# Weight conversion, an output projection and two evictions moved in a two-layer decoder kernel

## The chip, the cores and the metric

The kernel runs on one core of a Trainium2 chip. The metric is the time on the device in microseconds, the median of several runs. All times here are microseconds (us) unless marked ns.

## The reference

Eight sequences of 256 tokens with 256 channels go through two layers, each of three blocks with a residual and a layer norm behind every block. Cut to what matters:

```
# layer 0
x = ln(x + rwkv(x))                      # scan over tokens, 16 heads of 16, gated, own layer norm
x = ln(x + cross_attention(x, ctx))      # 16 heads of 64, causal; Wq, Wk, Wv: 256 -> 1024; Wo: 1024 -> 256; bias bo
x = ln(x + mixture_of_experts(x))        # 2 shared + 16 routed experts of width 128, top 4, exact gelu
# layer 1
x = ln(x + (x + mamba2(x)))              # in_proj, convolution over 4 taps, scan over 8 heads of 64, norm_w, out_proj
x = ln(x + mlstm(x, ctx, ctx))           # 4 heads of 64, matrix form, per-head norm
x = ln(x + ffn(x))                       # binarized W1, W2: alpha * sign(w), width 1024, exact gelu
```

## The kernel before, in words

The eight sequences are handled two at a time: `NS = 2` samples `s` side by side, `TURNS = 4` turns. Layer 0 runs through its four turns first and writes its result to memory (`xmid`); then layer 1 takes the four turns again. Each engine has a program of its own, and semaphores join them: `Lane.mark` gives a name to a point that an engine has reached, `at` is the point that another engine waits for. Every engine runs its instructions in the order in which they are issued, so a wait holds up all that is issued behind it.

**Layer 0, one turn.** The stages are rwkv, attention and the expert stage ("moe"). The attention of the 32 units (sample, head) is a software pipeline of steps `n`. In it the outputs of the heads are turned (`turn_out(s, m)` on TensorE, evicted by `turned` on ScalarE, and in turns 1 to 3 the low half by `turned_low`, L1545, on VectorE), and the output projection `out_proj(0)` of sample 0 follows. For sample 1 the last turn, `turn_out(1, 6)`, and `out_proj(1)` stand in the expert stage.

**The expert stage** is a stream of 18 items: pairs of experts `e = 0, 2, ... 16` for each sample. TensorE issues `expert_up` of item `i`, then `expert_down` of item `i - 2`. Between them ScalarE computes the gelu (L1236) and a 16 bit high half of it (L1239, mark `ahi`), and GpSimd the low half, the difference of the two (`lows()`, L2150, mark `alo`), for which `expert_down` waits. In `lows()` GpSimd also computes shifted and mixed inputs of the next turn (`entering`). VectorE adds each expert's output, gated (L1631), to `z`. In turn 0 `expert_up(0, 0)`, `turn_out(1, 6)`, `expert_up(0, 2)`, `expert_up(0, 4)`, `out_proj(1)` and `expert_down(0, 0)` follow each other on TensorE. VectorE takes the output of `out_proj(1)` in `residual(1, ...)`, behind the shared experts of sample 0, into `z2[1]`, and computes the statistics of a norm; ScalarE (`ln_rstd(1, "ln_2")`) and VectorE finish the norm, and TensorE turns the result at item 6.

**Two 16 bit halves of the weights.** In turn 0 the attention projections and `out_proj` multiply float32 weights. In turns 1 to 3 they multiply 16 bit halves of the scaled weights in three products (`THREE`). GpSimd makes these halves in turn 0, in place, weight by weight: `halves` (up), `halfd` (down), `halfk` (Wk), `halfv` (Wv), `halfq` (Wq), `halfo` (Wo). A weight is taken in groups of four blocks of 128 columns: five instructions for a group (L2172 to L2179). Its scratch is `half`, which is the memory of `z2[1]`, so VectorE's `residual(1, ...)` waits for the mark of the last weight converted ahead of it, and the conversion of a later weight waits for sample 1's shared experts. The call of `lows()` for turn 0 stands in this loop, ahead of `halfv`.

**Layer 1** has no loops: each engine follows a list of steps written out by hand, `PE_ORDER`, `ACT_ORDER`, `DVE_ORDER`, `POOL_ORDER`; `0.in.0.2` is the step `in` of turn 0 with the arguments 0 and 2, and a turn of `-` stands for steps done once. `load` turns a sample's input (`zTa`) and evicts it to `xT`; `in` and `zg` are parts of `in_proj`, `dt` its time step columns, `conv` the silu behind the convolution; `arow` is the exponential of `A_log`; `nw` multiplies `out_proj` by `norm_w` in place (L1325), for which the first `out` step waits (`wout`); `al` is the mean of |W| on VectorE (L1763, mark `alpha`) and the sign of W on ScalarE (L1330); `al2` on TensorE is the row of W2's scales, for which VectorE prepares a diagonal (L1771). In the last turn of layer 0 ScalarE evicts `zTa` of both samples between the last two `ln_rstd(..., "ln_3")`.

The helper `take` gives a matmul the next of the PSUM banks in turn, and waits until what was in it has been read.

Of the kernel before, what the change touches and what calls it, by code (L numbers as in the profile page):

```python
# [34 lines left out]
NS = 2  # L35
TURNS = B // NS
TT = T // P
# [36 lines left out]
def steps(text):  # L74

    got = []
    for word in text.split():
        turn, step, *n = word.split(".")
        got.append((None if turn == "-" else TURNS + int(turn), step) + tuple(int(x) for x in n))
    return got  # L80
# [32 lines left out]
    3.ztc.1 3.up.1.6 3.up.1.4 3.up.1.0 3.up.1.2 3.down.1""")  # L113

ACT_ORDER = steps("""
    0.in.0.2 -.arow -.al.0 0.in.0.0 -.al.1 0.zg.1.2 -.tr.0.1.4 0.zg.0.2 0.conv.0.2 0.dt.0
    0.in.1.4 0.conv.0.0 -.tr.0.0.0 0.in.0.4 0.zg.1.0 0.conv.1.4 0.in.1.2 0.conv.0.4 0.zg.0.0 1.load.0 0.conv.1.2
    0.in.1.0 0.dt.1 0.decay.0.0 0.decay.0.3 0.decay.0.2 0.conv.1.0 1.dt.0 0.decay.0.1 -.tr.0.1.0 1.load.1
    -.tr.0.0.4 0.decay.1.0 1.dt.1 -.nw 0.sq.0.2 0.sq.0.0 0.decay.1.3 0.rms.0 1.in.0.4 0.ln4.0 1.in.0.2 1.zg.0.0
    1.conv.0.4 0.decay.1.2 0.ztb.0 1.in.0.0 1.zg.0.2 1.conv.0.2 1.conv.0.0 0.gates.0 0.sq.1.2 2.load.0  # L120
    0.decay.1.1 1.decay.0.0 1.decay.0.1 0.sq.1.0 1.decay.0.2 1.in.1.4 0.rms.1 0.cell.0.0 1.conv.1.4 1.in.1.0
    0.ln4.1 0.nrm.0 0.read.0.0 0.cell.0.1 1.decay.0.3 1.in.1.2 1.sq.0.0 1.conv.1.0 0.ztb.1 1.zg.1.0 0.read.0.1
# [122 lines left out]
def build(nc, a, out, xmid, book):  # L245
    known = book.known
    with ExitStack() as ctx:
        sems = {}

        def sb(name, shape, dt=F32):  # L250
            return ctx.enter_context(nc.sbuf_tensor(name, shape, dt))
# [28 lines left out]
        xT = [sb(f"xT{s}", [P, KC, T]) for s in range(NS)]  # L280
# [56 lines left out]
        def flat(x):  # L337
            return x.rearrange("p a b -> p (a b)") if len(x.shape) == 3 else x
# [132 lines left out]
        def lane(eng, who):  # L471
            return Lane(nc, eng, who, book, sems, ctx)

        @block.tensor
        def _(eng):
# [252 lines left out]
            def expert_up(s, e):  # L728

                eng.wait_ge(*pe.at("zT2", s, "out"))  # L730
                o = take(("up", s, e), ("up", s, e, "out"))
                for j in range(2):
                    ins = group(o[:, j * T:j * T + T],
                                [(uph[:, (e + j) * KC + k, a_, :], zm[s][:, b_, k, :])
                                 for k in range(KC) for a_, b_ in ((0, 0), (0, 1), (1, 0))])
                ins.then_inc(*pe.up(("up", s, e)))
# [22 lines left out]
            for g in range(TURNS):  # L759
# [80 lines left out]
                for i in range(len(stream) + 2):  # L840
                    if i < len(stream):
                        expert_up(*stream[i])
                    if i == 0:
                        for m in range(6, AM, 2):
                            turn_out(1, m)
                    if i == 2:
                        out_proj(1)
                    if i >= 2:
                        expert_down(*stream[i - 2])
                    if i == 6:  # L850
                        transposes(1, "zT2", z2[1], ("z2", 1))
                    if i == 8:
                        router(1)
# [147 lines left out]
            for turn, step, *n in PE_ORDER:  # L1001
# [9 lines left out]
                if step == "in":  # L1011
                    s, m = n
                    colproj(s, "xbc", win[:, :, DI:2 * DI + 2 * DS], xT[s], [("zTa", s, "out")], m, m + 2, "c")
                if step == "zg":
                    s, m = n
                    colproj(s, "zg", win[:, :, 0:DI], xT[s], [("zTa", s, "out")], m, m + 2, "b")
                if step == "dsum":
                    s = n[0]
                    eng.wait_ge(*pe.at("dA", s))
                    cumsum(s, "cs", th(sm(s, 3), MH), MH)  # L1020
                if step == "csrow":
                    s = n[0]
# [6 lines left out]
                if step == "decay":  # L1029
                    s, pr = n  # L1030
# [7 lines left out]
                if step == "out":  # L1038
                    s = n[0]
# [3 lines left out]
                if step == "ztb":  # L1043
                    s = n[0]
# [3 lines left out]
                if step == "gain":  # L1048
                    s = n[0]
                    eng.wait_ge(*pe.at("lf", s))  # L1050
                    cumsum(s, "cs2", th(sx(s, 5), LH), LH)
                if step == "rows":
                    s = n[0]
# [4 lines left out]
                if step == "cell":  # L1058
                    s, pr = n
# [7 lines left out]
                if step == "ztc":  # L1067
                    s = n[0]
# [7 lines left out]
                if step == "down":  # L1076
                    s = n[0]
# [8 lines left out]
        def _(eng):  # L1086
            act = lane(eng, "act")
            A = nc.scalar.activation

            def psv(mark):  # L1090
                return ps[:, bank(act, mark), :]

            def ln_rstd(s, key, n, e=0, kind="X"):

                _, mv_, lnv_, rstd_ = stats(kind, s)
                eng.wait_ge(*act.at(key, s, "mv"))
                A(lnv_[:, 0:n], mv_[:, 0:n, 1], ACT.Ln, bias=eps[:, e:e + 1]).then_inc(*act.up())  # L1097
                eng.wait_ge(*act.own())
                A(rstd_[:, 0:n], lnv_[:, 0:n], ACT.Exp, scale=-0.5).then_inc(*act.up((key, s, "rstd")))

            def evict(mark, dst, n=512, outmark=None, scale=1.0):
                eng.wait_ge(*act.at(*mark))
                A(dst, psv(mark)[:, 0:n], ACT.Copy, scale=scale).then_inc(*act.up(outmark or mark + ("out",)))  # L1103
# [56 lines left out]
            for g in range(TURNS):  # L1160
# [86 lines left out]
                    if i == 9:  # L1247
                        gates(1)
                nc.scalar.preload_act_table_set("natural_log_exp_and_others")
                ln_rstd(0, "ln_3", TT)  # L1250
                if g == TURNS - 1:
                    act.turn = TURNS
                    for s in range(NS):
                        evict(("zTa", s), flat(xT[s]))
                    act.turn = g
                ln_rstd(1, "ln_3", TT)
            act.turn = None

            def softplus(s, key, x, e, l):
# [57 lines left out]
            for turn, step, *n in ACT_ORDER:  # L1317
                act.turn = turn
                s = n[0] if n else None
# [82 lines left out]
        def _(eng):  # L1402
            v = lane(eng, "dve")
# [245 lines left out]
            for g in range(TURNS):  # L1649
# [68 lines left out]
                for s in range(NS):  # L1718
                    for e in range(0, NE, 2):
                        if e == 0 and s == 0:  # L1720
                            for m in range(6, AM, 2):
                                turned_low(1, m)
                            route2(0)
                        if e == 0:
                            eng.wait_ge(*v.at("shared", s))
                            V_.scalar_tensor_tensor(z[s][:, :, :],
                                                    psv(("shared", s)).rearrange("p (t c) -> p t c", t=TT),
                                                    1.0 / UPS, z2[s][:, :, :], ALU.mult, ALU.add).then_inc(
                                *v.up(("shared", s, "out")))
                        else:  # L1730
                            for j in range(2):
                                gated(s, e + j)
                        if e in (14, 16) and g < TURNS - 1:

                            eng.wait_ge(*v.at("shifted", s))
                            mixed(s, e // 2 - 7)
                            if e == 16:
                                v.mark(("mixed_x", s))
                        if s == 0:
                            if e == 0:  # L1740
                                eng.wait_ge(*v.at("halfo" if g else "halfk"))
                                residual(1, "xo", z[1][:, :, :], z2[1], "ln_2")
                            if e == 2:
                                ln_apply(1, "ln_2", z2[1], z2[1], ("z2", 1))
                            if e == 8:
                                moe_low(1)
                            if e == 12:
                                route(1)
                            if e == 14:
                                route2(1)  # L1750
                    eng.wait_ge(*v.own())
                    ln_stats(s, "ln_3", z[s])
# [248 lines left out]
            for turn, step, *n in DVE_ORDER:  # L2001
                v.turn = turn
                s = n[0] if n else None
# [59 lines left out]
        def _(eng):  # L2063
# [92 lines left out]
            for mark, w, wh, read in (  # L2156
                    ("halves", up, uph, None), ("halfd", down, dnh, None), ("halfk", wkk, wkh, ("K", NS - 1, AM - 2)),
                    ("halfv", wvv, wvh, ("Vp", NS - 1, TT - 1, 1)), ("halfq", wq, wqh, ("Q", NS - 1, AM - 2)),
                    ("halfo", woo, woh, ("xo", NS - 1))):
                if read:  # L2160
                    eng.wait_ge(*po.reached((0,) + read))
                if mark == "halfv":
                    po.turn = 0
                    po.stage("low")
                    lows()
                    po.stage("halves")
                    po.turn = None
                    eng.wait_ge(*po.reached((0, "shared", NS - 1, "out")))
                w = flat(w).rearrange("p (n e) -> p n e", e=P)
                for n in range(0, w.shape[1], 4):  # L2170
                    w4 = w[:, n:n + 4, :]
                    G.tensor_scalar(w4, w4, UPS, None, ALU.mult).then_inc(*po.up())  # L2172
                    eng.wait_ge(*po.own())
                    G.tensor_copy(half[:, 0], w4).then_inc(*po.up())
                    eng.wait_ge(*po.own())
                    G.tensor_tensor(half[:, 1], w4, half[:, 0], ALU.subtract).then_inc(*po.up())
                    eng.wait_ge(*po.own())
                    for i in range(2):
                        G.tensor_copy(wh[:, n:n + 4, i, :], half[:, i]).then_inc(*po.up())  # L2179
                    eng.wait_ge(*po.own())  # L2180
                po.mark(mark)
# [7 lines left out]
            for turn, step, *n in POOL_ORDER:  # L2189
# [5 lines left out]
                if step == "ztc":  # L2195
                    s = n[0]
# [217 lines left out]
```

## Time and profile before

| | us |
|---|---|
| runs, median (lowest to highest) | 1180.75 (1179.8 to 1181.03) |
| the profiled execution, its own time | 1180.75 |
| its span | 1178.9 |
| TensorE matmuls busy | 1122.6 (95%) |
| VectorE busy | 827.5 (70%) |
| ScalarE busy | 688.1 (58%) |
| GpSimd busy | 324.6 (28%) |

The span is the stretch of the profiled execution in which instructions ran, from the first to the last; the execution's own time includes what lies around it. Layer 0's expert stages begin near 144, 327, 507 and 688 us; layer 1 begins near 743 us. PE is TensorE, DVE VectorE, ACT ScalarE, POOL GpSimd. L498 is the line of a helper that issues most matmuls. Matmuls overlap, so the distance between two starts says more than one duration.

### The profile page before, as it was taken

The numbers are of one execution on the slowest core, as the hardware profiler recorded it, in microseconds if no ns is written. First come the engines' busy times: TensorE is split into PE (matmuls) and PEld (weight loads), VectorE is DVE, ScalarE is ACT, GpSimd is POOL, SyncE is SP. The second block draws the span as 40 slices with busy tenths as digits, with TensorE's granted clock in tenths as the row PEclk, the third lists the DMA queues.
The fourth block names the chain that finished last, engine by engine and source line by source line (L and its number), as shares of the span: only waits on it lengthen the run. The fifth ranks groups of instructions, "written<-read, shape, count | busy, mean of one in ns | idle before, by whom it ended". The sixth has DMA issues, their size and how long they took to land.

```text
span 1178.9 us, 23661 instructions
## 1 busy us (share of the span) xinstructions
PE 1122.6 (95%) x8692; PEld 933.1 (79%) x8692; DVE 827.5 (70%) x2589; ACT 688.1 (58%) x1435; POOL 324.6 (28%) x354
## 2 busy tenths in 40 slices
PE   7999999999999999999999999899999999999996
PEld 6768888767888778888767888777787878788874
DVE  6726558865678865668774758888786878695673
ACT  4247554247665246665336565667757877957662
POOL 5699857980056000047000014110000000000000
PEclk9999999999999999999999999889987999998998
DMA  8200000100000100000102011200010100001000
GB/s 330 109 19 1 2 1 1 55 19 2 1 1 1 55 19 2 2 1 2 37 19 75 2 46 46 72 1 1 1 28 1 28 27 11 1 28 37 19 10 18
DMA packets 21393, 33.33 MB, mean 28 GB/s; under 512 B 11424, under 2 KB 12192, under 8 KB 20128
## 3 DMA queue, kind: packets, MB, share of 16 engines
q1 hardware_dynamic: 21280, 31.82, 8.0%
q8 instruction: 72, 1.18, 0.4%
q14 instruction: 41, 0.34, 0.1%
HBM read 27.62 MB, written 4.19 MB: 27 GB/s over the span
## 4 chain that ended last, share of the span: by engine, by line
PE 77%; DVE 12%; ACT 7%; issue 2%; POOL 0%; DMA 0%; DVEq 0%; SPq 0%; ACTq 0%
PE ps L498 47%; PE ps L654 4%; PE ps L672 2%; PE ps L671 2%; PE ps L646 2%; DVE z L1631 2%; PE ps L644 2%; PE ps L670 2%; DVE arena L1831 2%; PE ps L914 1%; PE ps L610 1%; PE ps L701 1%; PE ps L513 1%; DVE pq L1475 1%; ACT arena L1392 1%
## 5 line engine op out<-in xcount | busy, mean ns | idle before, releaser
L498 PE MATMUL ps<-wts,arena 128*128 128x256 f32 (+2 forms) x1008 | 197.7, 352 | 5.2 <-ACT arena L1392 3.2
L2150 POOL TENSOR_TENSOR pq<-pq 128x512 f16<-128x512 f32 x72 | 83.9, 1166 | 405.4 <-ACT pq L1239 405.4
L498 PE MATMUL ps<-arena,wts 128*128 128x256 f16 (+1 forms) x1344 | 184.0, 289 | 8.8 <-DVE arena L1445 6.5
L498 PEld LDWEIGHTS ps<-wts,arena 128*128 128x128 f32 (+1 forms) x1008 | 151.4, 152 | 40.9 <-ACT arena L1392 4.0
L498 PEld LDWEIGHTS ps<-arena,wts 128*128 128x128 f16 (+1 forms) x1344 | 149.1, 112 | 30.5 <-DVE arena L1445 6.9
L1631 DVE SCALAR_TENSOR_TENSOR z<-ps,small,z 128x256 f32<-128x256 f32 x256 | 123.9, 484 | 22.9 <-PE ps L498 6.0
L1516 DVE CUSTOM_DVE_ANT_0 pq<-ps,mb 128x128 f32<-128x128 f32 x128 | 36.8, 288 | 105.9 <-PE ps L646 105.3
L498 PE MATMUL ps<-wts,pq 128*128 128x256 f16 x864 | 106.4, 273 | 4.5 <-DVE z L1631 1.7
L498 PEld LDWEIGHTS ps<-wts,pq 128*128 128x128 f16 x864 | 83.4, 98 | 17.8 <-POOL pq L2150 3.4
L1236 ACT ACTIVATE pq<-ps 128x512 f32<-128x512 f32 x72 | 42.8, 595 | 83.8 <-PE ps L498 83.3
L1097 ACT ACTIVATE lnv<-mv,eps 128x2 f32<-128x2 f32 (+1 forms) x48 | 14.3, 298 | 131.6 <-DVE mv L1423 131.5
L1308 ACT ACT_TABLE_LOAD x70 | 89.8, 1283 | 1.2
L1103 ACT ACTIVATE arena<-ps 128x512 f32<-128x512 f32 (+2 forms) x112 | 62.8, 581 | 45.6 <-PE ps L498 38.1
L1134 ACT ACTIVATE pq<-pq,nms 128x128 f32<-128x128 f32 x128 | 51.0, 398 | 63.2 <-DVE nms L1518 61.9
L2198 POOL TENSOR_TENSOR z<-z,wts 128x512 f32<-128x512 f32 x8 | 10.3, 1292 | 262.4 <-PE ps L513 262.4
L498 PE MATMUL ps<-xT,wts 128*128 128x256 f32 x320 | 80.9, 400 | 0.9 <-ACT arena L1392 0.9
L1831 DVE SCALAR_TENSOR_TENSOR arena<-ps,wts,arena 128x253 f32<-128x253 f32 x144 | 66.9, 479 | 8.4 <-ACT arena L1288 4.9
L654 PE MATMUL ps<-ident,pq 128*128 128x128 f32 x384 | 66.7, 283 | 4.2 <-ACT pq L1103 3.3
L498 PEld LDWEIGHTS ps<-xT,wts 128*128 128x128 f32 x320 | 61.2, 199 | 10.1 <-ACT arena L1392 1.1
L1135 ACT ACTIVATE pq<-pq,nms 128x256 f32<-128x256 f32 x128 | 63.3, 494 | 0.0
L654 PEld LDWEIGHTS ps<-ident,pq 128*128 128x128 f32 x384 | 43.2, 148 | 24.6 <-ACT pq L1103 12.6
L2172 POOL TENSOR_SCALAR wts<-wts 128x512 f32<-128x512 f32 x34 | 52.2, 1537 | 22.4 <-DMA wts<-in_down 19.4
(290 smaller groups left out, 2517.1 us busy)
## 6 DMA issues: line engine op xcount, KB each, us to landing
cT<-in_cT SPq DMA_DIRECT2D x16, 256.0 KB, 2.8
wts<-in_up SPq DMA_DIRECT2D x1, 2304.0 KB, 18.7
wts<-in_down SPq DMA_DIRECT2D x1, 2304.0 KB, 23.7
xT<-in_xT SPq DMA_DIRECT2D x8, 256.0 KB, 4.1
xin<-in_x SPq DMA_DIRECT2D x8, 256.0 KB, 2.9
xmid<-xin SPq DMA_DIRECT2D x8, 256.0 KB, 2.0
wts<-in_w SPq DMA_DIRECT2D x2, 1024.0 KB, 4.9
wts<-in_c SPq DMA_DIRECT2D x16, 128.0 KB, 3.1
```

The costliest lines, as they stand in the source:

```text
L498: ins = mm(out_, l, r, start=(n == 0), stop=(n == len(pairs) - 1))
L654: ins = nc.tensor.transpose(o[:, j * P:j * P + P], pbuf(n)[:, j * P:j * P + P], ident[:, :])
L1103: A(dst, psv(mark)[:, 0:n], ACT.Copy, scale=scale).then_inc(*act.up(outmark or mark + ("out",)))
L1134: A(pb[:, 0:P], pb[:, 0:P], ACT.Exp, scale=-1.0, bias=nm[:, 0:1]).then_inc(*act.up())
L1135: A(pb[:, P:SBLK], pb[:, P:SBLK], ACT.Exp, scale=-1.0, bias=nm[:, 1:2]).then_inc(*act.up(("E", s, h)))
L1236: A(flat(abuf(s, e)), psv(("up", s, e)), ACT.Gelu, scale=1.0 / UPS).then_inc(*act.up(("up", s, e, "out")))
L1308: nc.scalar.preload_act_table_set(name)
L1516: V_.tensor_tensor_reduce(pb[:, 0:P], src[:, 0:P], mb[:, 0:P], -1.0, FAR, ALU.add, ALU.min, nm[:, 0:1]).then_inc(*v.up())
L1631: V_.scalar_tensor_tensor(z[s][:, t, :], src[:, t * C:t * C + C], gcol, z[s][:, t, :], ALU.mult, ALU.add).then_inc(*v.up(("dn", s, e, "out ...
L1831: V_.scalar_tensor_tensor(xb[:, m, d:T], src[:, j * T:j * T + T - d], ck[:, m, k:k + 1], xb[:, m, d:T], ALU.mult, ALU.add).then_inc(*v.up( ...
L2150: G.tensor_tensor(lo, abuf(s, e), hi, ALU.subtract).then_inc(*po.up(("alo", s, e)))
L2172: G.tensor_scalar(w4, w4, UPS, None, ALU.mult).then_inc(*po.up())
```

## The change

Four edits. In layer 0's expert stage TensorE issues `out_proj(1)` in item 0, right behind `turn_out(1, 6)`, rather than in item 2, ahead of `expert_down(0, 0)`. On GpSimd the call of `lows()` for turn 0, with the wait for sample 1's shared experts, stands ahead of `halfq` rather than `halfv`, so Wv is converted before it; and VectorE's `residual(1, ...)` in turn 0 waits for `halfv`. ScalarE's two evictions of `zTa` leave the end of layer 0 and become the steps `0.load.0` and `0.load.1` of `ACT_ORDER`, behind `arow` and `nw`, which move to the front of that list. No instruction is added or removed.

```
 ACT_ORDER = steps("""
-    0.in.0.2 -.arow -.al.0 0.in.0.0 -.al.1 0.zg.1.2 -.tr.0.1.4 0.zg.0.2 0.conv.0.2 0.dt.0
+    -.arow -.nw 0.load.0 0.load.1 0.in.0.2 -.al.0 0.in.0.0 -.al.1 0.zg.1.2 -.tr.0.1.4 0.zg.0.2 0.conv.0.2 0.dt.0
     0.in.1.4 0.conv.0.0 -.tr.0.0.0 0.in.0.4 0.zg.1.0 0.conv.1.4 0.in.1.2 0.conv.0.4 0.zg.0.0 1.load.0 0.conv.1.2
     0.in.1.0 0.dt.1 0.decay.0.0 0.decay.0.3 0.decay.0.2 0.conv.1.0 1.dt.0 0.decay.0.1 -.tr.0.1.0 1.load.1
-    -.tr.0.0.4 0.decay.1.0 1.dt.1 -.nw 0.sq.0.2 0.sq.0.0 0.decay.1.3 0.rms.0 1.in.0.4 0.ln4.0 1.in.0.2 1.zg.0.0
+    -.tr.0.0.4 0.decay.1.0 1.dt.1 0.sq.0.2 0.sq.0.0 0.decay.1.3 0.rms.0 1.in.0.4 0.ln4.0 1.in.0.2 1.zg.0.0
...
                     if i == 0:
                         for m in range(6, AM, 2):
                             turn_out(1, m)
-                    if i == 2:
                         out_proj(1)
                     if i >= 2:
                         expert_down(*stream[i - 2])
...
                 nc.scalar.preload_act_table_set("natural_log_exp_and_others")
-                ln_rstd(0, "ln_3", TT)
-                if g == TURNS - 1:
-                    act.turn = TURNS
-                    for s in range(NS):
-                        evict(("zTa", s), flat(xT[s]))
-                    act.turn = g
-                ln_rstd(1, "ln_3", TT)
+                for s in range(NS):
+                    ln_rstd(s, "ln_3", TT)
...
                             if e == 0:
-                                eng.wait_ge(*v.at("halfo" if g else "halfk"))
+                                eng.wait_ge(*v.at("halfo" if g else "halfv"))
                                 residual(1, "xo", z[1][:, :, :], z2[1], "ln_2")
...
                     eng.wait_ge(*po.reached((0,) + read))
-                if mark == "halfv":
+                if mark == "halfq":
                     po.turn = 0
                     po.stage("low")
                     lows()
```

## Rows read from the trace of the kernel before

**Rows 1.** The page, parts 1 and 4: busy time, and the chain by engine.

```profile
PE 1122.6 (95%) x8692; PEld 933.1 (79%) x8692; DVE 827.5 (70%) x2589; ACT 688.1 (58%) x1435; POOL 324.6 (28%) x354
...
PE 77%; DVE 12%; ACT 7%; issue 2%; POOL 0%; DMA 0%; DVEq 0%; SPq 0%; ACTq 0%
```

**Rows 2.** TensorE's waits over the span: total us, times, longest.

```profile
PE ps L995 <- DVE wts L1771: 4.4, 1, 4.4
...
PE ps L914 <- ACT arena L1392: 2.7, 2, 2.4
...
PE ps L498 <- ACT wts L1325: 0.9, 1, 0.9
```

**Rows 3.** GpSimd's timeline, 30 to 330 us: start, length, instruction.

```profile
126.48 1.49 POOL L2172 TENSOR_SCALAR wts<-wts 128x512 f32<-128x512 f32 x1
...
144.24 1.17 POOL L2179 COPY wts<-z 128x512 f16<-128x512 f16 x2
146.94 1.16 POOL L2150 TENSOR_TENSOR pq<-pq 128x512 f16<-128x512 f32 x1 [1.53 <-ACT pq L1239]
...
201.11 1.49 POOL L2172 TENSOR_SCALAR wts<-wts 128x512 f32<-128x512 f32 x1
...
261.33 1.17 POOL L2179 COPY wts<-z 128x512 f16<-128x512 f16 x2
```

**Rows 4.** TensorE's timeline, turn 0, start of the expert stage.

```profile
145.74 2.78 PE L498 MATMUL ps<-arena,wts 128*128 128x256 f16 x24
148.36 7.07 PE L498 MATMUL ps<-wts,arena 128*128 128x256 f32 x32
155.27 1.47 PE L498 MATMUL ps<-wts,pq 128*128 128x256 f16 x12
...
166.33 1.48 PE L498 MATMUL ps<-wts,pq 128*128 128x256 f16 x12 [0.34 <-POOL pq L2150]
```

**Rows 5.** ScalarE's timeline in turn 0: the eviction of the turned heads.

```profile
146.67 0.58 ACT L1103 ACTIVATE arena<-ps 128x512 f32<-128x512 f32 x1
```

**Rows 6.** TensorE's timeline behind `turn_out(1, 6)`, turns 1 and 3.

```profile
328.89 2.78 PE L498 MATMUL ps<-arena,wts 128*128 128x256 f16 x24
...
689.89 2.78 PE L498 MATMUL ps<-arena,wts 128*128 128x256 f16 x24
```

**Rows 7.** VectorE's timeline in the same turns: low half of the turned heads.

```profile
330.19 0.69 DVE L1545 TENSOR_TENSOR arena<-ps,arena 128x512 f16<-128x512 f32 x1 [1.85 <-ACT arena L1103]
...
691.43 0.69 DVE L1545 TENSOR_TENSOR arena<-ps,arena 128x512 f16<-128x512 f32 x1 [2.82 <-ACT arena L1103]
```

**Rows 8.** TensorE's timeline where layer 1 begins.

```profile
744.62 5.35 PE L498 MATMUL ps<-xT,wts 128*128 128x256 f32 x24
749.81 0.95 PE L498 MATMUL ps<-wts,xT 128*128 128x8 f32 x8
755.16 1.23 PE L995 MATMUL ps<-wts,onesq 128*128 128x128 f32 x4 [4.40 <-DVE wts L1771]
```

**Rows 9.** ScalarE's timeline from there: eviction, norm, `arow`, and later `nw`.

```profile
743.74 0.60 ACT L1103 ACTIVATE xT<-ps 128x512 f32<-128x512 f32 x1 [1.54 <-PE ps L513]
...
747.77 0.20 ACT L1099 ACTIVATE rstd<-lnv 128x2 f32<-128x2 f32 x1
...
748.78 0.20 ACT L1322 ACTIVATE wts<-wts 128x8 f32<-128x8 f32 x1
...
798.26 1.69 ACT L1325 ACTIVATE wts<-wts 128x256 f32<-128x256 f32 x4
```

**Rows 10.** TensorE by stretch: length, busy (instructions), granted clock, DMA share, GB/s.

```profile
752.00:756.00 4.00, 0.84 (x4) 0.71 0.86 242
756.00:760.00 4.00, 4.00 (x13) 0.50 0.22 82
760.00:764.00 4.00, 4.00 (x23) 0.94 0.00 0
954.00:960.00 6.00, 3.48 (x30) 1.00 0.01 3
```

More of the change, by code:

```diff
@@ L115 @@
 ACT_ORDER = steps("""
-    0.in.0.2 -.arow -.al.0 0.in.0.0 -.al.1 0.zg.1.2 -.tr.0.1.4 0.zg.0.2 0.conv.0.2 0.dt.0
+    -.arow -.nw 0.load.0 0.load.1 0.in.0.2 -.al.0 0.in.0.0 -.al.1 0.zg.1.2 -.tr.0.1.4 0.zg.0.2 0.conv.0.2 0.dt.0
     0.in.1.4 0.conv.0.0 -.tr.0.0.0 0.in.0.4 0.zg.1.0 0.conv.1.4 0.in.1.2 0.conv.0.4 0.zg.0.0 1.load.0 0.conv.1.2
     0.in.1.0 0.dt.1 0.decay.0.0 0.decay.0.3 0.decay.0.2 0.conv.1.0 1.dt.0 0.decay.0.1 -.tr.0.1.0 1.load.1
-    -.tr.0.0.4 0.decay.1.0 1.dt.1 -.nw 0.sq.0.2 0.sq.0.0 0.decay.1.3 0.rms.0 1.in.0.4 0.ln4.0 1.in.0.2 1.zg.0.0
+    -.tr.0.0.4 0.decay.1.0 1.dt.1 0.sq.0.2 0.sq.0.0 0.decay.1.3 0.rms.0 1.in.0.4 0.ln4.0 1.in.0.2 1.zg.0.0
     1.conv.0.4 0.decay.1.2 0.ztb.0 1.in.0.0 1.zg.0.2 1.conv.0.2 1.conv.0.0 0.gates.0 0.sq.1.2 2.load.0
@@ L845, in _ @@
                             turn_out(1, m)
-                    if i == 2:
                         out_proj(1)
@@ L1249, in _ @@
                 nc.scalar.preload_act_table_set("natural_log_exp_and_others")
[L1250 to L1256, printed above, removed]
+                for s in range(NS):
+                    ln_rstd(s, "ln_3", TT)
             act.turn = None
@@ L1740, in _ @@
                             if e == 0:
-                                eng.wait_ge(*v.at("halfo" if g else "halfk"))
+                                eng.wait_ge(*v.at("halfo" if g else "halfv"))
                                 residual(1, "xo", z[1][:, :, :], z2[1], "ln_2")
@@ L2161, in _ @@
                     eng.wait_ge(*po.reached((0,) + read))
-                if mark == "halfv":
+                if mark == "halfq":
                     po.turn = 0
```

## The prediction

> **What bounds the kernel now.** I read the page first: TensorE is busy for 95% of the span and holds 77% of the chain that ended last [rows 1]. So a microsecond taken from TensorE's queue is a microsecond of time, and work of another engine is free as long as TensorE doesn't wait for it. Then the list of what TensorE waited for, longest in total first [rows 2]: it holds few waits of over 1 us, one of 4.4 us where layer 1 begins, and no line for the weight conversion of GpSimd (L2172 to L2179), so no matmul ever waits for converted weights. Then the timelines, each engine by itself, of the three places that the diff touches: the start of turn 0's expert stage on GpSimd, TensorE and ScalarE [rows 3 to 5], the same place in turns 1 and 3 on TensorE and VectorE [rows 6, 7], the step into layer 1 on TensorE and ScalarE [rows 8, 9]; and the granted clock around long and short stops [rows 10].
>
> **Part 1: Wv's conversion is moved ahead of turn 0's low halves.** GpSimd's queue runs the conversion loop: up, down, Wk, then `lows()`, then Wv, Wq, Wo. Now `lows()` comes one weight later. Wk's four groups run from 126.48 to 145.41 (144.24 + 1.17), that is 18.93 us, 4.73 a group, with the next step 0.08 later [rows 3]. Wv has the same size, 16 blocks, four groups, so it should run from 145.49 to 164.4. The twelve later groups, Wv, Wq and Wo, took 201.11 to 262.5, 5.1 each [rows 3]; that is the upper bound, 20.5 us for four. I take 18.9: VectorE has little to do in this stretch, as in Wk's.
>
> Behind the conversion in the queue stands the first L2150, which writes `alo` (0, 0). It began at 146.94 and takes 1.16; now it begins at 164.4 and ends at 165.6. `expert_down(0, 0)` waits for it. Before, that product began at 155.27 [rows 4], 7 us after its input was there (148.10): `expert_up` (0, 2) and (0, 4) and the whole of `out_proj(1)` lay ahead of it. They still do, in another order. `out_proj(1)` now waits for the eviction of the turned heads on ScalarE, which ends at 147.25 [rows 5], so it begins at 147.25 rather than 145.74, takes the 6.91 us from 148.36 to 155.27, and the two ups take 2.62 [rows 4]: TensorE is out of work at 156.8, and waits 8.8 us until 165.6. The product starts 10.3 us late, the 1.5 us at the turned heads included.
>
> Then the clock. Around the one long stop of before, 750.76 (749.81 + 0.95) to 755.16 [rows 8], the granted clock falls: 0.71 in 752 to 756, 0.50 in the next 4 us, 0.94 in the next [rows 10]. With two levels, 2.4 and 1.2 GHz, 0.71 is 2.3 us at the low one and 0.94 is 0.5 us; so it was low from 753.7 to 760.5, 5.3 us of them with work in hand, and half of these, 2.6 us, were lost. The stop of 8.8 us is twice as long, and the same loss follows: +2.6. The Trainium skill (TensorE: Matmul & The Clock Gate, Why this matters for your kernels) asks for no long idle gap between bursts of matmuls, as the clock then goes back to its lower rate. By that rule, the trace agrees: the sum would be the same 2.6.
>
> What part of it is hidden? The next dependency is `expert_down(0, 8)`, which waits for a chain that begins at the shared product: residual and norm statistics, three table loads on ScalarE, gelu, low half. It began 11.06 us after `expert_down(0, 0)` (155.27 to 166.33), of which eight steps of 1.31 (24 matmuls in 2.62, so 12 in 1.31) explain 10.5 [rows 4]. So 0.6 us was waiting, and the slow clock fills it: hidden 0.5. GpSimd's own catching up fits in: three low halves of 1.16 and the shifting work between them are ready before TensorE asks. Turn 0: 10.3 + 2.6 - 0.5 = +12.4, bounded by 10.3 (no fall of the clock) and 14.5 (groups at 5.1 and 0.5 more of catching up). VectorE's new wait, `halfv` in place of `halfk` before `residual(1)`, costs nothing: it ends at 164.4, before the shared product that this engine waits for anyway; without this cover it would be those 8 us again, not more. What Wv's earlier conversion gives back in turn 1 is nothing, as nothing waited for it [rows 2].
>
> **Part 2: `out_proj(1)` right behind the turned heads, turns 1 to 3.** Its 48 matmuls stay as they are. But they wait for `oth(1, 6)`, which ScalarE evicts behind a gelu and a cast, and whose low half VectorE then writes (L1545). In turn 1 that ends at 330.88 (330.19 + 0.69) [rows 7]; TensorE is free at 328.89 [rows 6], where it had the two ups as cover. So 2.0 us of stop. Turn 2 repeats these rows, 1.3 us apart like them. In turn 3 it is 692.12 - 689.89 = 2.2 [rows 6, 7]. Earlier statistics for the norm don't follow: on VectorE `residual(1)` stands behind the shared product, whatever is ready. Three turns: 2.0 + 2.0 + 2.2 = +6.2. The bounds: 0, if something else had let TensorE run no earlier anyway (no wait in this place says so), and 6.2 + 3 x 2.6 = 14.0, if the clock falls at each. I keep 6.2, since a stop of 2.4 us at 957 us [rows 2] lies in a stretch whose clock stayed at 1.00 [rows 10].
>
> **Part 3: the start of layer 1 on ScalarE.** Before, the two evictions of `zTa` stood between the norms of the two samples; the first ran at 743.74, and TensorE went on at 744.62 with 24 + 8 matmuls up to 750.76, then stood still for 4.40 until VectorE's scale (L1771) let `al2` go at 755.16 [rows 8, 9]. Now they stand behind the second norm, ending at 747.97 (747.77 + 0.20), behind `arow`, 0.20, and behind `nw`, four copies, 1.69 [rows 9]. With the eviction's own 0.60 that is 750.45, and TensorE stands still from 744.6 to then: 5.9 us. The 6.1 us of matmuls follow (744.62 to 750.76), plus the 2.6 of a low clock, so `al2` starts at 759.2, with VectorE long ready. Before, it started at 755.16 and the 2.6 came behind it: 757.8. Cost +1.5 (5.9 - 4.4). Above, it could be +3.2: ScalarE's Sign pass stands behind the first block, whose matmuls take 3.5 instead of 1.7 us at the low clock. Back comes the wait for `wout` later, where `nw` ran for 1.69 at 798.26 [rows 9] and TensorE waited 0.9 [rows 2]; I take -0.85. Sum +0.65.
>
> **Sum.** 12.4 + 6.2 + 0.65 = 19.25. The profiled execution took 1180.75, span 1178.9 and 1.85 around it, and is itself the median of the three runs. 1180.75 + 19.25 = 1200.0.
>
> **Rivals.**
> 1. The clock keeps its rate over the stop in turn 0, or its loss is hidden by the chain: 2.1 less, 1197.9. For it: the short stop did no harm [rows 10]. Against: this one is longer than the one that did.
> 2. The clock falls at the 2 us stops too: 3 x 2.6 = +7.8, 1207.8. For it: the diff makes one such stop in each turn, right behind a run of short ones. Against: the row of 954 to 960 [rows 10]. The Trainium skill (TensorE: Matmul & The Clock Gate, A second HAM failure mode: psum-queue depth-cycling) tells of a kernel whose frequent small stops between groups of matmuls made the clock swing between its levels; by it, this rival would be the forecast.
> 3. The stop at the turned heads is not real, because `take` or ScalarE already set the pace: 1200.0 - 6.2 = 1193.8. Against: in turn 1 no wait stands before the ups at 328.89 [rows 6].
> 4. GpSimd stays behind through sample 0 of turn 0, each low half late, as its groups take 5.1 and its queue also carries the next turn's shifted inputs: +2 to +4, 1203. The groups at 4.73 and at 5.1 [rows 3] show that they vary. The Trainium skill (GPSIMD Engine Reference, Key points) says that GpSimd shares its way to SBUF with VectorE and that the two contend when VectorE reads two SBUF inputs, which would fit the slower groups.
> 5. Other side: part 1 is hidden and part 3 wins. The 6.1 us of matmuls fall into VectorE's wait of 4.4, so 4.4, the 2.6 of clock and 0.85 go: 1180.75 + 6.2 - 7.85 = 1179.1. It takes Wv's four groups by 155.6, in 10.1 us (2.5 each, where the rows have 4.73), and `zTa` out at 744.3 as before, which ScalarE's order forbids. The second norm alone ends at 747.97.
>
> **How the numbers follow.** Forecast 0.64, with its own range 1197 to 1204; rival 1 0.11, rival 2 0.07, rival 3 0.06, rival 4 0.09, rival 5 0.03. Rivals 1, 3 and 4 lie inside 1193 to 1207; outside are most of rival 2, rival 5 and what I haven't thought of. A change of under 0.2% (2.4 us) can't be told from none by this measurement. Only rival 5 is near or below that: faster 0.02, same 0.02, slower 0.96.
>
> **What would show it.** GpSimd's first L2150 near 164.4 instead of 146.94; a wait of `PE L498 <- POOL L2150` of 8 to 9 us, with the clock low behind it; three waits of 2 us on L1545; no wait on L1771, but one of nearly 6 us on ScalarE's `zTa` eviction, which now stands behind L1325; none on L1325 at 800. Wrong would make it: a first L2150 that comes much earlier, a TensorE that has other work in that stop, or a layer 1 whose many short waits fall differently once its first steps are in another order.

## The result and the profile after

| | before | changed |
|---|---|---|
| median of 6 runs, us | 1180.78 (1179.24 to 1191.25) | 1199.75 (1198.45 to 1211.37) |
| ratio, with its 95% interval | | 1.0168 [1.0132, 1.0204] |
| profiled execution, us | 1180.75 | 1202.34 |
| its span, us; mean granted clock | 1178.9; 0.972 | 1200.6; 0.965 |

The kernel is 19.0 us slower by the medians; 19.25 was forecast. TensorE's waits in the changed kernel, longest in total first (total us, times, longest):

```profile
PE ps L498 <- POOL pq L2144: 9.8, 5, 8.5
PE ps L498 <- DVE arena L1439: 6.4, 2, 6.0
PE ps L498 <- issue: 6.0, 3, 2.2
PE ps L498 <- ACT xT L1102: 5.7, 2, 5.4
```

Three of these four are new; those on VectorE's scale and on `nw` in [rows 2] are gone. The second is old: it is the wait ahead of the first matmul of all, 6.1 us in before, which was before's longest and which [rows 2] leave out. Of the new ones the first belongs to part 1, the next to part 2 (three stops whose releaser this view leaves open), the last to part 3. Above line 846 a line number of the changed kernel is that of before less 1 to 6.

**Part 1**, the changed kernel in turn 0: GpSimd's, TensorE's and ScalarE's timelines.

```profile
145.71 1.49 POOL L2166 TENSOR_SCALAR wts<-wts 128x512 f32<-128x512 f32 x1
...
163.38 1.16 POOL L2173 COPY wts<-z 128x512 f16<-128x512 f16 x2
164.63 2.26 POOL L2144 TENSOR_TENSOR pq<-pq 128x512 f16<-128x512 f32 x2
```

```profile
147.56 7.17 PE L498 MATMUL ps<-wts,arena 128*128 128x256 f32 x32 [1.40 <-ACT arena L1102]
154.57 2.78 PE L498 MATMUL ps<-arena,wts 128*128 128x256 f16 x24
165.83 2.74 PE L498 MATMUL ps<-wts,pq 128*128 128x256 f16 x12 [8.48 <-POOL pq L2144]
168.37 2.77 PE L498 MATMUL ps<-arena,wts 128*128 128x256 f16 x12
170.93 1.62 PE L498 MATMUL ps<-wts,pq 128*128 128x256 f16 x12
...
179.42 1.48 PE L498 MATMUL ps<-wts,pq 128*128 128x256 f16 x12 [0.32 <-POOL pq L2144]
```

```profile
171.17 0.60 ACT L1235 ACTIVATE pq<-ps 128x512 f32<-128x512 f32 x1 [12.53 <-PE ps L498]
...
172.45 1.28 ACT L1096 ACT_TABLE_LOAD   x1
```

Wv's groups run from 145.71 to 164.54, 18.8 us, and the first low half starts at 164.63, where [rows 3] had 146.94. TensorE waits 8.5 us, and from the first start behind the stop to the next it is 2.54 us for 12 matmuls, where [rows 4] had 1.31. TensorE by stretch (length, busy, granted clock, DMA share, GB/s), turn 0 and turn 2 of the changed kernel:

```profile
160.00:164.00 4.00, 0.00 (x0) 0.62 0.00 0
164.00:168.00 4.00, 2.17 (x11) 0.50 0.01 2
168.00:172.00 4.00, 4.00 (x24) 0.60 0.02 4
```

```profile
524.00:528.00 4.00, 2.57 (x16) 0.78 0.01 4
528.00:532.00 4.00, 4.00 (x31) 0.80 0.00 0
```

The clock falls to 1.2 GHz during the stop and is back at 171.2. **Part 2**: `out_proj(1)` in turns 1 to 3 on TensorE (compare [rows 6]), then VectorE's low half of the turned heads in turn 1.

```profile
343.64 5.40 PE L498 MATMUL ps<-wts,arena 128*128 128x256 f16 x48 [1.94 <-issue]
...
525.43 7.07 PE L498 MATMUL ps<-wts,arena 128*128 128x256 f16 x48 [1.94 <-issue]
...
710.71 5.40 PE L498 MATMUL ps<-wts,arena 128*128 128x256 f16 x48 [2.17 <-issue]
```

```profile
342.85 0.69 DVE L1539 TENSOR_TENSOR arena<-ps,arena 128x512 f16<-128x512 f32 x1 [1.86 <-ACT arena L1102]
```

The low half ends at 343.54 and TensorE starts 0.10 later; in turns 2 and 3 it is 0.10 and 0.11. So the releaser is this instruction, as the prediction had it. In turn 2 the 48 matmuls take 7.07 instead of 5.40: a low clock followed that stop, and not the two others. **Part 3**: the start of layer 1 and its first `out` step on TensorE, then ScalarE (compare [rows 8, 9]).

```profile
771.03 7.58 PE L498 MATMUL ps<-xT,wts 128*128 128x256 f32 x24 [5.42 <-ACT xT L1102]
...
779.25 0.69 PE L994 MATMUL ps<-wts,onesq 128*128 128x128 f32 x4
...
820.99 3.69 PE L498 MATMUL ps<-wts,arena 128*128 128x256 f32 x16
```

```profile
768.81 1.69 ACT L1319 ACTIVATE wts<-wts 128x256 f32<-128x256 f32 x4
770.40 1.05 ACT L1102 ACTIVATE xT<-ps 128x512 f32<-128x512 f32 x2
```

A stop of 5.4 us ahead of the first block took the place of 4.4 us ahead of `al2`, and the first `out` step has no wait left.

### The profile page after: what moved, and what is told of

The parts are those of the page before. It is cut to its first block, busy times and chain, and to the rows that moved or that the text cites. A ratio compares the mean times of both kernels' runs of the same rounds, so it can differ in the third digit from the quotient of the medians.

```text
span 1200.6 us, 23661 instructions
## 1 busy us (share of the span) xinstructions
PE 1129.4 (94%) x8692; PEld 936.4 (78%) x8692; DVE 819.3 (68%) x2589; ACT 687.6 (57%) x1435; POOL 322.1 (27%) x354
## 4 chain that ended last, share of the span: by engine, by line
PE 67%; POOL 10%; DVE 9%; ACT 8%; issue 3%; DMA 2%; SPq 1%; DVEq 0%; POOLq 0%; ACTq 0%
PE ps L498 42%; POOL wts L2166 3%; PE ps L654 3%; POOL z L2170 3%; POOL wts L2173 3%; DVE z L1625 2%; DMA wts<-in_down 2%; PE ps L671 2%; PE ps L672 2%; PE ps L646 2%; PE ps L913 1%; PE ps L644 1%; POOL z L2168 1%; PE ps L513 1%; PE ps L670 1%
## 5 line engine op out<-in xcount | busy, mean ns | idle before, releaser
L498 PE MATMUL ps<-wts,arena 128*128 128x256 f32 (+2 forms) x1008 | 199.5, 355 | 11.7 <-issue 6.0
L498 PE MATMUL ps<-arena,wts 128*128 128x256 f16 (+1 forms) x1344 | 185.7, 291 | 8.5 <-DVE arena L1439 6.4
L498 PEld LDWEIGHTS ps<-wts,arena 128*128 128x128 f32 (+1 forms) x1008 | 152.1, 153 | 49.0 <-issue 6.9
L498 PEld LDWEIGHTS ps<-arena,wts 128*128 128x128 f16 (+1 forms) x1344 | 150.3, 113 | 30.9 <-DVE arena L1439 6.8
L498 PE MATMUL ps<-wts,pq 128*128 128x256 f16 x864 | 107.8, 275 | 12.9 <-POOL pq L2144 9.8
L498 PEld LDWEIGHTS ps<-wts,pq 128*128 128x128 f16 x864 | 84.0, 99 | 27.1 <-POOL pq L2144 12.2
L498 PE MATMUL ps<-xT,wts 128*128 128x256 f32 x320 | 81.5, 403 | 6.5 <-ACT xT L1102 5.4
L498 PEld LDWEIGHTS ps<-xT,wts 128*128 128x128 f32 x320 | 61.5, 201 | 16.5 <-ACT xT L1102 5.7
```

Of the source, the lines that this page charges most:

```text
L498: ins = mm(out_, l, r, start=(n == 0), stop=(n == len(pairs) - 1))
```

## The experiments

Layer 1 has many stretches at the low clock, and they differ from one execution of a kernel to the next: the kernel before alone had medians of 1180.7, 1187.6 and 1186.0 us in the three sets of runs below. Its times gather near 1180 and near 1188 us, so a median of ten runs can fall to either side, and the ratios here aren't those of the medians. So besides the ratios, each profile is read by stretches: how much later a step starts than in before's profile, less the same difference at `turn_out(1, 6)` of turn 0 (the L701 row; 145.31 in before), ahead of which no edit acts. "Turn 1" to "turn 3" are the first L582 of the turn (218.09, 398.86, 578.57 in before), "squares" the first L498 `ps<-onesq,arena` (803.6), "last" the last matmul. All in us.

| | ratio [95%] | turn 1 | turn 2 | turn 3 | squares | last |
|---|---|---|---|---|---|---|
| changed | 1.0168 [1.0132, 1.0204] | 12.8 | 14.5 | 18.2 | 20.7 | 21.4 |
| changed again | (one run, 1198.2) | 11.8 | 13.5 | 15.6 | 17.6 | 17.5 |
| part 1 | 1.0082 [1.0048, 1.0116] | 12.5 | 12.1 | 12.1 | 10.4 | 16.2 |
| part 1, TensorE fed | 1.0060 [1.0030, 1.0091] | 9.8 | 9.4 | 9.4 | 7.7 | 7.3 |
| half of part 1 | 0.9999 [0.9971, 1.0028] | 0.2 | 0.2 | 0.3 | 0.8 | 7.2 |
| part 2 | 1.0077 [1.0047, 1.0107] | 1.7 | 3.8 | 5.9 | 8.2 | 8.1 |
| part 2 in item 1 | 1.0005 [0.9974, 1.0037] | 0.4 | 1.2 | 2.0 | 1.5 | 1.5 |
| part 3 | 0.9988 [0.9955, 1.0021] | 0.0 | 0.0 | 0.0 | -1.8 | 4.0 |
| part 3 without nw | 0.9996 [0.9962, 1.0030] | 0.0 | 0.0 | 0.0 | -2.4 | 0.0 |
| nw alone, early | 1.0010 [0.9981, 1.0039] | 0.0 | 0.0 | 0.0 | -0.8 | 9.7 |
| nw early, wait filled | 0.9961 [0.9923, 0.9999] | 0.0 | 0.0 | 0.0 | -2.8 | -3.2 |

(Where one L582 record was missing, the L594 behind it was used, less the 1.32 between them.)

The parts add up. At turn 3 part 1 has 12.1 and part 2 has 5.9, of which 1.7 are a stop in turn 0 that lies inside part 1's; part 3 has 0.0. That makes 16.3. The changed kernel had 18.2, of which 1.7 are a fall of the clock in turn 2 (below), so 16.5, and in its second profile 15.6.

**Part 1 alone.**

```
-                if mark == "halfv":
+                if mark == "halfq":
...
-                                eng.wait_ge(*v.at("halfo" if g else "halfk"))
+                                eng.wait_ge(*v.at("halfo" if g else "halfv"))
```

> The kernel before, with part 1 alone: Wv converted ahead of turn 0's low halves, and VectorE's wait for halfv. My theory (TensorE out of work behind GpSimd's queue, then a slow clock): expert_down(0, 0) of turn 0 starts 10.3 us late, 2.5 us go to the low clock, 0.4 come back in turn 1; time 1180.8 + 12.4 = 1193.2, and a wait of L498 on GpSimd's L2150 of about 10.2 us. Rival (the conversion is hidden and part 2 makes the stop): 1180.8 to 1182. Rival (GpSimd stays behind through the stage): over 1195, with further waits on L2150.

Median 1193.17 of 8 runs, against 1180.67 for before. TensorE's timeline in turn 0:

```profile
165.18 2.74 PE L498 MATMUL ps<-wts,pq 128*128 128x256 f16 x12 [10.23 <-POOL pq L2150]
167.71 2.35 PE L498 MATMUL ps<-arena,wts 128*128 128x256 f16 x12
169.90 1.47 PE L498 MATMUL ps<-wts,pq 128*128 128x256 f16 x12
```

A stop of 10.2 us, as expected, and 4.7 us for the two steps behind it instead of 2.6. The stop is there without part 2, so the rival that lays it on part 2 falls. GpSimd isn't behind for long: turn 1 starts 12.5 late, which is the 10.4 by which the product is late and 2.1 at the low clock, and 0.4 comes back between turn 1 and turn 2.

**Part 1 with TensorE fed during the stop**, in `expert_down` of turn 0:

```
+                if pe.turn == 0 and s == 0 and e == 0:
+                    o = take(("shared", s), ("shared", s, "out"))
+                    busy(o, 60)
                 eng.wait_ge(*pe.at("alo", s, e))
```

> Part 1 alone as in the run with Wv ahead, and 60 matmuls of 384 columns that nobody reads, written to the bank that expert_down(0, 0) is about to use, while TensorE waits for the low half (their result is overwritten). They take some 9.8 us, less than the stop. If the low clock behind the stop costs 2.5 us, this runs at 1193.2 - 2.5 = 1190.7 and expert_down(0, 2) follows expert_down(0, 0) at the fast rate, 2.6 us later rather than 5.1. Rival (the delay behind the stop is GpSimd catching up, not the clock): 1193.2, unchanged.

The added matmuls' results are overwritten. Median 1189.26 of 10 runs, in the same set as the run above. TensorE in turn 0:

```profile
155.16 9.91 PE L504 MATMUL ps<-sbig,identb 128*128 128x384 bf16 x60
164.91 1.47 PE L498 MATMUL ps<-wts,pq 128*128 128x256 f16 x12
166.22 1.47 PE L498 MATMUL ps<-arena,wts 128*128 128x256 f16 x12
```

Two stretches, of the run unfed and of the run fed:

```profile
164.00:168.00 4.00, 2.82 (x14) 0.50 0.02 4
```

```profile
164.00:168.00 4.00, 4.00 (x36) 1.00 0.00 0
```

The clock stays at 1.00, the steps behind the stop are 1.31 apart, and turn 1 starts 9.8 late rather than 12.5. Of these 2.7 us, 0.6 lie ahead of the product itself (it started 9.75 rather than 10.39 late, as the low half was ready a little earlier in this execution: 163.60 against 163.97 on GpSimd, against a TensorE that was later). The other 2.1 are the clock. GpSimd catching up, the rival, would have stayed.

**Two of Wv's four groups ahead.**

```
-                    ("halfv", wvv, wvh, ("Vp", NS - 1, TT - 1, 1)), ...
+                    ("halfw", wvv, wvh, ("Vp", NS - 1, TT - 1, 1)), ("halfv", wvv, wvh, None), ...
...
-                for n in range(0, w.shape[1], 4):
+                for n in dict(halfw=(0, 4), halfv=(8, 12)).get(mark, range(0, w.shape[1], 4)):
```

> The kernel before, with two of Wv's four groups ahead of turn 0's low halves, the other two behind them. My theory: out_proj(1) and two ups cover GpSimd until 155.3; two groups end at 154.9 and the first low half at 156.1, so TensorE waits 0.8 us, too short for the clock: +0.8, less up to 0.2 given back in turn 1, 1181.3. Rival (a moved group costs its own length, or half of what four cost): +6, 1187. The first low half comes 9.4 us later than before either way.

GpSimd, then TensorE:

```profile
154.72 2.27 POOL L2150 TENSOR_TENSOR pq<-pq 128x512 f16<-128x512 f32 x2
```

```profile
155.93 1.48 PE L498 MATMUL ps<-wts,pq 128*128 128x256 f16 x12
```

The product started at 155.93, 0.2 late against before, just as the first low half ended, and turn 1 is 0.2 late. Two groups are hidden but for that, four cost 12.5: the cost isn't the conversion's length but what of it reaches past the cover. The 0.8 expected was missed by the 0.7 that GpSimd ran further ahead of TensorE in this execution. The low half began 7.3 us later, not 9.4: 1.4 of the difference is time in which GpSimd had stood idle for ScalarE in before [rows 3]. (The 7.2 of the last matmul arise in layer 1, whose program is unchanged, at low clocks after 1050 us; the mean clock was 0.966.)

**Part 2 alone.**

```
                     if i == 0:
                         for m in range(6, AM, 2):
                             turn_out(1, m)
-                    if i == 2:
                         out_proj(1)
```

> The kernel before, with part 2 alone: out_proj(1) right behind the turned heads in all four turns. My theory: turns 1 to 3 stop for 2.1, 2.1 and 2.3 us, turn 0 for 1.4 at the eviction, which is now not hidden by anything: 1180.8 + 7.9 = 1188.7. If the clock falls at such a stop, 1.7 more for each. Rival (the stops are a product of part 1's delay): 1180.8 to 1182. Rival (out_proj early shortens the norm's chain): under 1180, the wait of 0.34 us at expert_down(0, 8) gone.

Median 1190.8 of 10 runs; the stops on TensorE:

```profile
PE ps L498 <- issue: 6.0, 3, 2.2
...
PE ps L498 <- ACT arena L1102: 1.4, 1, 1.4
...
PE ps L498 <- POOL pq L2149: 1.4, 4, 0.3
```

The steps from column to column are 1.7, 2.1, 2.1 and 2.3 us: one stop in each turn, and nothing else. The waits of 0.3 at `expert_down(0, 8)` are all there still, so the early projection shortens no chain. The clock fell at none of the three stops of 2 us here. Turn 0's step was 1.7 where 1.4 was expected. In the changed kernel turn 0's 1.4 us lie inside the stop on GpSimd.

**Part 2 in item 1.**

```
-                    if i == 2:
+                    if i == 1:
                         out_proj(1)
```

> The kernel before, with out_proj(1) in item 1, so behind expert_up(0, 2), 1.31 us of other work, rather than two. My theory: stops of 0.1 in turn 0 and 2.1 - 1.3 = 0.8, 0.8 and 1.0 in turns 1 to 3, +2.7 in all: 1183.4. Rival (a stop of any length costs the same, or the place alone costs): +8 as in item 0. The start of turn 3's expert stage would be 1.6 to 1.7 late by my theory.

```profile
512.74 5.40 PE L498 MATMUL ps<-wts,arena 128*128 128x256 f16 x48 [0.62 <-issue]
...
695.07 5.40 PE L498 MATMUL ps<-wts,arena 128*128 128x256 f16 x48 [0.86 <-issue]
```

The delays are 0.4, 0.8, 0.8 and 1.0 (3.0 in all at `al2`; the low clock from 784 us was shorter than before's and took 1.5 back). One step of 1.31 us in front takes 1.3 off each stop.

**Part 3 alone**: the same edits to ScalarE as in the change.

> The kernel before, with part 3 alone: the two evictions and arow, nw in front of layer 1's list on ScalarE. My theory: a stop of 5.4 us ahead of 0.in.0.2 takes the place of the 4.4 us ahead of al2, the clock is low behind either, and the wait for wout goes: +0.2 by the changed kernel's trace (+0.65 by the prediction), 1181.0 to 1181.5. Rival (part 3 carries a good part of the 19 us): 1184 or more. Rival (filling VectorE's wait wins): 1179 or less.

The median was 1183.74 of 10 runs, the ratio 0.9988 with an interval that holds no change. TensorE:

```profile
750.30 7.51 PE L498 MATMUL ps<-xT,wts 128*128 128x256 f32 x24 [5.41 <-ACT xT L1103]
...
758.46 0.69 PE L995 MATMUL ps<-wts,onesq 128*128 128x128 f32 x4
```

`al2` starts 3.2 us later than before's 755.16, but finds the clock at full rate, where before's found it low. The next 60 us decide more than that: before's clock was low again from 781 to 791, this one's only between 785 and 789, and the squares came 1.8 early. The 4.0 at the last matmul arise behind 1093 us, up to where it was 0.8 late. So part 3 has no cost of its own that can be told apart; a good part of the 19 us isn't here.

**Part 3 without `nw`**: `-.arow 0.load.0 0.load.1 0.in.0.2` in front, and `-.nw` where it was.

> The kernel before, with part 3 but nw left where it was in ScalarE's list. My theory: nw's four copies are 1.69 of the 5.4 us of stop ahead of 0.in.0.2, so the stop is 3.7; the 6.1 us of matmuls end near 755 to 757, about where VectorE's scale is ready, and the wait of 0.9 us for wout is back. If the clock falls at 3.7 us of stop, al2 starts near 757; if not, at 755.2 as before. Rival (the stop comes from the second norm alone): 5.4 us again.

```profile
748.55 8.00 PE L498 MATMUL ps<-xT,wts 128*128 128x256 f32 x24 [3.82 <-ACT xT L1103]
...
757.19 0.69 PE L995 MATMUL ps<-wts,onesq 128*128 128x128 f32 x4
```

The stop is 3.8, so `nw` is 1.6 of the 5.4; the clock fell here too, and `al2` started at 757.2, as in the first of the two cases expected.

**`nw` alone, early**: `0.in.0.2 -.arow -.nw -.al.0`.

> The kernel before, with nw alone moved up in ScalarE's list, behind arow, where ScalarE waits 3.25 us for VectorE anyway. My theory: nothing at layer 1's start (al2 as before), and the wait of 0.9 us for wout goes: -0.9, 1179.8. Rival (nw's gain comes from something else in part 3): no change at the first out step. Rival (the 1.7 us in front delay the Sign passes): al2 or the steps behind it later by up to 1.

```profile
748.70 1.70 ACT L1325 ACTIVATE wts<-wts 128x256 f32<-128x256 f32 x4
752.04 1.91 ACT L1330 ACTIVATE wts<-wts 128x2048 f32<-128x2048 f32 x1 [1.65 <-DVE wts L1766]
```

`nw` fits into ScalarE's own wait, the Sign pass is as early as before, and the squares come 0.8 early. That is the gain inside part 3, and it needs nothing else of it. In the time it can't be seen: this profile had a mean clock of 0.962 and lost 10 us behind 860 us.

**`nw` early and the wait filled**: the run above, `0.zg.0.2` ahead of `-.al2` on TensorE, and

```
-                eng.wait_ge(*pe.at("al2diag"))
                 o = take("al2row", "al2row_out")
+                busy(o, 15)
+                eng.wait_ge(*pe.at("al2diag"))
```

> The run before this one, and 0.zg.0.2 ahead of al2 on TensorE, and 15 matmuls of 384 columns that nobody reads in the rest of its wait for VectorE's scale. My theory: the wait of 4.4 us takes in the 1.7 of 0.zg.0.2, and the clock stays at 1.00, which is worth 2.6 us: -0.9 - 1.7 - 2.6 = -5.2 at the first out step, 1175.6 if layer 1's later low stretches stay as they are. Rival (ScalarE or VectorE sets the pace behind al2, so TensorE only waits elsewhere): -0.9 to -2.

Median 1178.78 of 9 runs against 1187.59, ratio 0.9961 with an interval that ends at 0.9999: it only just leaves out no change. In its profile the last matmul came 3.2 us early. TensorE:

```profile
752.29 2.60 PE L504 MATMUL ps<-sbig,identb 128*128 128x384 bf16 x15
...
756.77 0.44 PE L988 MATMUL ps<-ident,wts 128*128 128x128 f32 x2 [0.60 <-ACT wts L1331]
758.05 0.41 PE L988 MATMUL ps<-ident,wts 128*128 128x128 f32 x2 [0.84 <-DVE small L1802]
...
761.36 1.97 PE L498 MATMUL ps<-xT,wts 128*128 128x256 f32 x8 [0.73 <-DVE arena L1832]
```

The expectation of -5.2 failed. The clock stayed up, but behind `al2` TensorE now waits 0.60, 0.84 and 0.73 us for the other two engines. The block of `0.in.1.2`, at 766.86, began 1.5 us early rather than 4.3 (the 1.7 and 2.6 of the expectation): the low clock and the work behind the stop had been hiding ScalarE and VectorE. That was the rival. Its mechanism is seen; its size, -0.9 to -2, isn't, as the squares came 2.8 early, and here the next low clock, from 781 us, was also shorter (6.9 us for 10.2).

**The changed kernel again.**

> The changed kernel once more, for the clock. Its profile showed a low clock of 3.4 us behind turn 2's stop of 2.1 us, and none behind those of turns 1 and 3. If that is chance, this profile has it in another turn or in none, and without it the span is 1.7 us shorter up to layer 1: turn 3's expert stage then starts 16.6 to 16.8 us later than before's rather than 18.5. Rival (it belongs to turn 2): the same stretch at 1.2 GHz again.

In turn 2 (TensorE's timeline, then by stretch):

```profile
524.23 5.40 PE L498 MATMUL ps<-wts,arena 128*128 128x256 f16 x48 [1.94 <-issue]
```

```profile
524.00:528.00 4.00, 3.77 (x35) 1.00 0.01 4
```

No fall in turn 2, nor in turns 1 and 3. It was chance, worth 1.7 us of the first profile's excess over the median. The step from turn 2 to turn 3 is 2.1 us here, and was 3.7 there. Turn 0 differs too:

```profile
164.56 2.74 PE L498 MATMUL ps<-wts,pq 128*128 128x256 f16 x12 [7.46 <-POOL pq L2144]
```

The stop is 7.5 us and the product 9.3 late, where the first profile had 8.5 and 10.3. GpSimd's first low half started 1.0 us earlier against TensorE here, as the whole conversion did. So the cost of part 1 itself moves by about 1 us from one execution to the next.

## Why the prediction was right, and which steps missed

It was right in sign, in size and in its main mechanism; three of its small terms missed, in different directions. The stretches are those of the changed kernel's first profile, but for what a row names otherwise.

| step | predicted | measured | from |
|---|---|---|---|
| Wv ahead of `alo` (0, 0): product late | +10.3 | +10.3 | 165.83 - 155.27 - 0.25 |
| clock behind the stop | +2.6 | +2.6 | three steps, 6.56 instead of 3.93 |
| of it hidden at `expert_down(0, 8)` | -0.5 | -0.1 | it started 13.59 behind the product instead of 11.06, so 2.53 |
| given back in turn 1 | 0 | -0.4 | turn 1 to turn 2, part 1 alone |
| stops in turns 1 to 3 | 2.0, 2.0, 2.2 | 2.1, 2.1, 2.3 | part 2 alone |
| start of layer 1, with `wout` | +0.65 | +0.2 | turn 3 to squares, 2.5, less 2.3 |

(0.25 is the difference at the alignment point; 18.2 to 20.7 is 2.5, and 2.3 of it is turn 3's stop.) The measured column sums to 19.1; the medians are 19.0 apart. That it meets the medians, and the forecast within 0.3, is in part luck: the column leaves out the 1.7 of turn 2's low clock and what layer 1 adds, the last matmul was 21.4 late in one profile of the changed kernel and 17.5 in the other, and before's own median moved by 7 us from set to set.

**Part 1 was right, and its reason is shown.** The order of the queue, the four groups at 4.7 us and the first low half within 0.3 us were as worked out. Half of the move costs 0.2, all of it 12.5; the stop exists without part 2. Feeding TensorE takes the clock's loss away. That 10.3 and 2.6 were met to the tenth is luck. The product was 10.3 late in one profile of the changed kernel, 9.3 in the other and 10.4 in part 1 alone. And the step to the clock, that a stop twice as long brings the same loss, isn't what happened: the clock was low for 10.2 us in the changed kernel, 161.0 to 171.2, not for 6.8 as in before's, and the loss was half of what lay behind the stop: 2.6, but 2.9 in its second profile and 2.1 in part 1 alone. The Trainium skill (TensorE: Matmul & The Clock Gate, Why this matters for your kernels) warns of long idle gaps between matmuls; by that rule, the trace agrees: the stops of 3.8, 4.4, 5.4, 7.5, 8.5 and 10.2 us here each had matmuls at 1.2 GHz behind them.

**The hidden 0.5 was wrong.** The prediction took the norm's chain to begin at the shared product and run at its own pace while TensorE is slow. It doesn't: ScalarE's three table loads stand behind the gelu of `expert_up(0, 6)`, which is itself a product of the slow stretch. It began at 171.17 and the loads at 172.45, where the shared product's statistics alone (171.02 on VectorE) would have let them go earlier. So the chain slid with TensorE by the two slow steps ahead of that gelu, and the wait of `expert_down(0, 8)` stayed at 0.32 (0.34 in before). Only what is slow behind it can be hidden: in the second profile the third step was slow too (1.75 instead of 1.31), and there the wait was gone and the start again 13.59 behind the product. So the term was between 0.1 and 0.4, by where the low clock ends.

**Nothing given back in turn 1 was wrong by 0.4.** It rested on the list of waits, and no matmul waits for Wv's halves. But with Wv out of the way, GpSimd has 8 instead of 12 groups left in turn 1. The same 0.4 appears in each profile with part 1 (12.5 to 12.1, fed 9.8 to 9.4), and at one place: ahead of the mask matmuls at 251.83 of before (L631), where TensorE had waited for an eviction of ScalarE's (L1198) that stands behind a norm's statistics on VectorE. GpSimd's conversion ran until 262.5 in before, beside VectorE's work for that norm, and ended at 253.4 in part 1 alone, ahead of it. One of VectorE's instructions in before, and in part 1 alone:

```profile
245.99 0.88 DVE L1504 TENSOR_TENSOR z<-z,xin 128x512 f32<-128x512 f32 x1
```

```profile
257.73 0.69 DVE L1504 TENSOR_TENSOR z<-z,xin 128x512 f32<-128x512 f32 x1
```

From 242.18 to the statistics at 246.91 VectorE gained 0.45: L1504 took 0.69 instead of 0.88 twice, L1498 0.69 instead of 0.77 once. L1198 came 0.45 less late for it and TensorE 0.4. That GpSimd beside them is what made them longer is argued from this; no run changes it alone.

**The stops of part 2 were right** to 0.1 each; the 0.1 is the path from VectorE's instruction to TensorE, which was left out. Rival 2, a fall of the clock at them, happened once in nine stops of this length (three profiles with three each). It explains 1.7 of the 2.6 us by which the profile exceeds the median. But the row that the prediction set against it was chosen too narrowly. Before's trace has two stops of that size in layer 1, and the clock fell behind one of them:

```profile
1156.53 1.09 PE L513 MATMUL ps<-ident,z 128*128 128x128 f32 x4 [2.69 <-DVE z L1429]
```

The granted clock is 0.55 from 1156 to 1160 us, and it fell at this stop of 2.7 us in all twelve profiles. The stop of 2.4 us of [rows 10] kept its clock in before, but not with part 1 alone and not with `nw` alone early. So 6.2 without a loss of clock was a good choice for stops of 2.1 us, but it had less room than the prediction thought.

**Part 3's +0.65 was too much by 0.5**, within what a changed pattern of low clocks does (in the second profile the same difference is -0.4). The stop (5.4 where 5.9 was expected; the prediction counted from 744.6, and TensorE's last turning of `zTa` ends at 744.8; `arow`, `nw` and the eviction overlap by some 0.1 each) and the `wout` wait (0.86 gained between the matmuls ahead of the first `out` step, 21.6 late, and the step itself, 20.7) were as described. The loss at the low clock was smaller, 2.2 (8.2 from 771.03 to `al2`, for 6.0 at full rate) for 2.6. The clock was low for 6.8 us both times, but 2.5 of them lay in this stop and 1.5 in before's, so less was left for the work.

Of the other rivals, 1 falls by the slow steps behind the stop, 3 by the three stops of part 2, and 4 by TensorE's waits on GpSimd: behind the one of 8.5 us there are only four of 0.3, as in before.

Rival 5 had supposed that filling VectorE's wait is worth 7 us. No run filled all of it with useful work; the one that moved 1.7 us of work there and kept the clock up had 4.3 to gain and was 1.5 us early behind it, and 0.8 came from `nw`.

## What to carry to other kernels

Where the limiting engine waits for an engine that works through a queue, the price of putting something in that queue is what reaches past the cover, and is zero up to it: find the first waiting instruction behind it and measure its slack. Here it is 8.6 us: the 7.2 between the low half's end and its product, and the 1.5 that GpSimd itself stood idle ahead of the low half. Against 18.9 of work this leaves the 10.3. An independent product moved right behind its producer's last step, without the two items that lay between, stops for the whole latency of the eviction, each time. And a stop can be dearer than its length, by the slow matmuls behind it, while filling one is worth less than its length, as the other engines had been hidden in it.

## What was not expected of the hardware

- Between matmuls, stops of 2.1 us lowered the clock in one case of nine, the one of 2.4 us in two profiles of twelve, the one of 2.7 us in all twelve, and 3.8 us and more in every case; and in layer 1 the clock also fell, from 781 to 791 us of before, in a stretch whose longest wait was 1.6 us, among many short matmuls.
- With the same program, layer 1's low stretches made executions differ by up to 10 us: part 3's profile was 0.8 us behind at 1093 us and 4.0 at the end, `nw` alone 0.8 ahead at the squares and 9.7 behind at the end. A change of 1 us in this kernel is seen in the stretch where it acts, not in the time.
